# Spectral weights on two DMA queues: real parts from GpSimd, imaginary parts from ScalarE

## The edit

The real part of each chunk stays on GpSimd's queue and the imaginary part goes to ScalarE's. The waits of a transfer for the transfers of the chunk before are gone; what is left is the wait for the memory that a transfer overwrites. ScalarE issues the imaginary parts of chunks 0 and 1 between its copies of group 14 and its store of group 13, and those of chunks 2 and 3 after its last store and ahead of the negated copies.

```diff
+        def weights(k, part):
+            first = k * XS < MODES
+            x0 = k * XS if first else 2 * MODES - (k + 1) * XS
+            name = (("w1_re", "w1_im") if first else ("w2_re", "w2_im"))[part]
+            return a[name][:, :, x0:x0 + XS, :].rearrange("i o x y -> i o (x y)")
+
...
                     pool.wait_ge(h_done, 2 * (groups - BUFS + 2 * (k - 1)))
-                first = k * XS < MODES
-                x0 = k * XS if first else 2 * MODES - (k + 1) * XS
-                for part, name in enumerate(("w1_re", "w1_im") if first else ("w2_re", "w2_im")):
-                    if k >= 1:
-
-                        pool.wait_ge(w_in[2 * k + part - 2], 16)
-                    pool.dma_start(wts[k][C * part:C * part + C],
-                                   a[name][:, :, x0:x0 + XS, :].rearrange("i o x y -> i o (x y)")
-                                   ).then_inc(w_in[2 * k + part], 16)
+                pool.dma_start(wts[k][0:C], weights(k, 0)).then_inc(w_in[2 * k], 16)
...
             for g in range(groups):
                 if g + 1 < groups:
                     copy_projections(g + 1)
+                if g == groups - 3:
+                    for k in range(2):
+                        act.dma_start(wts[k][C:], weights(k, 1)).then_inc(w_in[2 * k + 1], 16)
                 store_spectrum(g)
+            for k in range(2, chunks):
+
+                act.wait_ge(h_done, 2 * (groups - BUFS + 2 * (k - 1)))
+                act.dma_start(wts[k][C:], weights(k, 1)).then_inc(w_in[2 * k + 1], 16)
             for b in range(batch):
                 act.wait_ge(modes_made, b + 1)
```

## The program it belongs to

```python
def _fno_layer(x, w1_re, w1_im, w2_re, w2_im, conv_w, conv_b, gn_w, gn_b):
    w1 = w1_re + 1j * w1_im          # each (64, 64, 16, 16)
    w2 = w2_re + 1j * w2_im
    x_ft = jnp.fft.rfft2(x, axes=(-2, -1))     # x: (16, 64, 256, 256)
    top = jnp.einsum('bixy,ioxy->boxy', x_ft[:, :, :MX, :MY], w1)
    bot = jnp.einsum('bixy,ioxy->boxy', x_ft[:, :, H - MX:, :MY], w2)
    ...
    x_spec = jnp.fft.irfft2(out_ft, s=(H, W), axes=(-2, -1))
    x_loc = jnp.einsum('oi,bixy->boxy', conv_w, x) + conv_b[None, :, None, None]
    h = jax.nn.gelu(x_spec + x_loc + x, approximate=False)
    ...                              # group normalisation, 32 groups
    return h * gn_w[None, :, None, None] + gn_b[None, :, None, None]

def _L1_conv_ref(x, w_r, w_i, w_j, w_k, T):
    f = fwht(fwht(x, axis=-1), axis=-2)
    f = jnp.einsum('oc,bchw->bohw', Wq, f)
    f = jnp.sign(f) * jnp.maximum(jnp.abs(f) - T, 0.0)
    y = ifwht(ifwht(f, axis=-1), axis=-2)
    return y + x
```

## The kernel as it stood

| | |
|---|---|
| median of 3 runs | 1137.1 us (1134.92, 1161.3, 1137.1) |
| profiled execution, slowest core | span 1149.3 us |
| spans of the 8 cores | 1136.6 to 1149.3 us |
| mean granted TensorE clock, die 0 and die 1 | 0.902 and 0.905 |
| busy share of the span: PE, PEld, DVE, ACT, POOL | 86%, 74%, 52%, 50%, 17% |
| weight transfers, issue to landing | 21.0 us (real), 22.5 us (imaginary) |
| first product of modes with weights | at 180.85 us |
| TensorE's last product of modes with weights ends | at 234.3 us |
| second part loads its first modes | from 238.70 us |

### Profiler output for the unedited kernel

One profiled execution on the slowest core, in us unless ns is written; L12 is line 12 of the kernel. 1 busy time (PEld: TensorE's weight loads), 2 busy tenths in 40 slices (PEclk: granted clock), 3 DMA queues, 4 the chain that ended last, 5 costly groups with the idle time before them and its releaser, 6 DMA issues.

```text
span 1149.3 us, 18480 instructions; the slowest of 8 cores (1136.6 to 1149.3 us)
## 1 busy us (share of the span) xinstructions
PE 983.3 (86%) x7876; PEld 846.9 (74%) x7876; DVE 601.3 (52%) x778; ACT 573.8 (50%) x699; POOL 197.0 (17%) x82
## 2 busy tenths in 40 slices
PE   3778803569969979999999999997997999999997
PEld 1333303456549979999999996556996999999997
DVE  0211111325545546676767687444564667676767
ACT  0212201227657635556666565557653556665654
POOL 0000111000000003223232343000001322323231
PEclk9999957779987877889999999998786889999999
DMA  8999999859969931333343457995981233334334
GB/s 227 293 273 269 235 203 198 174 119 205 207 139 233 246 107 58 127 110 135 126 139 124 136 158 185 209 206 141 238 225 36 94 128 116 138 124 135 127 132 147
DMA packets 87809, 190.28 MB, mean 166 GB/s; under 512 B 11152, under 2 KB 14640, under 8 KB 85680
## 3 DMA queue, kind: packets, MB, share of 16 engines
q1 hardware_dynamic: 77376, 170.87, 54.3%
q0 software_dynamic: 4224, 16.78, 7.4%
q10 hardware_dynamic: 6128, 1.45, 0.7%
HBM read 120.64 MB, written 68.44 MB: 165 GB/s over the span
## 4 chain that ended last, share of the span: by engine, by line
PE 55%; DMA 12%; ACT 5%; DVE 5%; issue 1%; SPq 1%; ACTq 0%; DVEq 0%
PE psum L711 19%; PE psum L745 10%; PE psum L729 10%; DMA normed<-image 6%; PE psum L718 6%; PE psum L661 6%; DMA over<-x 4%; ACT image L757 3%; PE psum L632 3%; PE psum L699 2%; DMA sign<-x 1%; ACT image L805 1%; DVE along_w L960 1%; ACT along_w L825 1%; DVE resid L987 1%
## 5 line engine op out<-in xcount | busy, mean ns | idle before, releaser
L863 POOL TENSOR_TENSOR over<-over,thr 128x1024 f32<-128x1024 f32 x62 | 164.9, 2660 | 730.9 <-ACT over L821 730.9
L711 PEld LDWEIGHTS psum<-wht_full,image 128*128 128x128 f32 x1024 | 231.5, 311 | 7.8 <-issue 4.6
L711 PE MATMUL psum<-wht_full,image 128*128 128x128 f32 x1024 | 229.2, 382 | 4.2 <-DVE image L944 4.2
L960 DVE TENSOR_TENSOR along_w<-psum,along_w 128x1024 fp32r<-128x1024 f32 x64 | 78.4, 1224 | 171.0 <-ACT along_w L825 171.0
L699 PE MATMUL psum<-mix,image 128*128 128x128 f32 x1024 | 144.2, 316 | 11.7 <-DVE image L944 6.6
L699 PEld LDWEIGHTS psum<-mix,image 128*128 128x128 f32 x1024 | 142.7, 230 | 12.9 <-DVE image L944 7.7
L745 PE MATMUL psum<-wht,along_h 128*128 128x256 f32 x1024 | 144.6, 296 | 7.0 <-DVE along_h L1000 7.0
L745 PEld LDWEIGHTS psum<-wht,along_h 128*128 128x128 f32 x1024 | 133.9, 205 | 8.4 <-DVE resid L987 6.7
L729 PE MATMUL psum<-wht,freq 128*128 128x256 f32 x1024 | 137.0, 289 | 0.0
L729 PEld LDWEIGHTS psum<-wht,freq 128*128 128x128 f32 x1024 | 131.3, 198 | 0.5 <-issue 0.4
L825 ACT ACTIVATE along_w<-psum 128x1024 fp32r<-128x1024 f32 x64 | 65.7, 1027 | 130.3 <-PE psum L711 130.3
(11 more groups left out here) (70 smaller groups left out, 1022.5 us busy)
## 6 DMA issues: line engine op xcount, KB each, us to landing
image<-x SPq DMA_DIRECT2D x16, 2048.0 KB, 28.1
resid<-normed SPq DMA_DIRECT2D x63, 512.0 KB, 3.7
y<-resid SPq DMA_DIRECT2D x63, 512.0 KB, 2.8
normed<-image SPq DMA_DIRECT2D x24, 1024.0 KB, 10.4
xin<-x SPq DMA_DIRECT2D x80, 256.0 KB, 7.3
image<-w_re POOLq DMA_DIRECT2D x4, 2048.0 KB, 21.0
image<-w_im POOLq DMA_DIRECT2D x4, 2048.0 KB, 22.5
over<-x SPq DMA_DIRECT2D x32, 256.0 KB, 7.4
```

Of the source, the lines that this page charges most:

```text
L711: mm = pe.matmul(psum[:, bank + o, at:at + P], mixed[:, 2 * t + f, 2 * i + o, :], k["wht_full"][:, 0, 0:P], start=True, stop=True)
L863: pool.tensor_tensor(both, both, k["thr"][:, :].unsqueeze(1).broadcast_to([P, 2, 2 * W]), ALU.subtract).then_inc(over_made, 1)
L960: dve.tensor_tensor(along_w[:, 1, :], psum_of("fwd_w"), along_w[:, 0, :].bitcast(FP32), ALU.subtract).then_inc(copied[slot], 1)
```

## On the chip

Slower: a run takes 1.6% more time than it did.

The changed kernel took 1158.24 us (median of 4 runs, 1155.88 to 1163.03) beside 1137.83 us for the kernel before. The ratio is 1.016, 95% interval 1.0101 to 1.0219: slower by 1.0 to 2.2%. The profiled execution has a span of 1157.1 us on its slowest core.

The account below looks back on a forecast made before the run. Input transform and mode products run in sequence under full DMA engines: stores land near 198 us, plus 19 and some 5, products start near 222, plus some 30, stage ends near 252 instead of 234.3, +18; total 1155 us, range 1141 to 1170.

Parts of the forecast that it names:

- Removing the waits brings next to nothing: GpSimd's weight transfers: bytes stay, so the removed waits between them give back about 2 us.
- Less than half of the engines for the imaginary parts: DMA engines before the stores land: real parts, in 4 KB packets, probably take more than half of them.
- Stores landing at about 198 us: Last spectrum stores, behind two imaginary parts in ScalarE's queue: 63 us from 135, so about 198.
- the 12.6 MB that the forecast counted: Bytes expected to move before the last stores land: nearly 12.6 MB at about 200 GB/s, 63 us.
- Five microseconds for holding the negated copies: ScalarE, held by its next two weight issues, runs the negated copy late: some 5 us before the products.
- the 19 taken from before: From the last loads of modes to the first product: 19 us, as in the kernel before.
- Products in 30 us behind a late start: Mode products: eight rows take 7.54 us, all 32 some 30, with all weights but the last landed at the start.
- the term +18 us: End of the mode products stage: near 252 us instead of 234.3.
- A cheaper hardware queue, the way to a faster kernel: ScalarE's queue moves weights at 273 GB/s against 197 and stores are not held: 11 us off 8.4 MB, 1126 us.
- Its other condition: For the faster outcome of 1126 us, the stores must not be held.
- Later stages only shift: Stages after the mode products start later but are otherwise unchanged; no size of their own given.

## Review

### Why the prediction was right, and which of its terms were off

The forecast was slower, 1155 us in a range of 1141 to 1170; measured were 1158.24 us, ratio 1.016. It put the loss in the first part: the last modes come back late because ScalarE's queue holds two weight transfers ahead of the last stores, the products start late, and 18 us are left at the end of that stage. That path is the one measured. The closeness of the total is in part luck: on the mean of the cores the stage lost 14.9 us, about 3 less than forecast, and the medians lie 20.4 us apart, some 5 more than the stage explains.

**Main cause.** ScalarE stood still for 49 us in its second issue of an imaginary part (133.55 to 182.64 us on the slowest core), and 9 us more in the store after it, with the last copies and spectrum stores of the transform behind it. The modes were read back 38.7 us later and the products started 36.0 us later; 14.4 us of that were left at the start of the second part. With one wait added to the kernel before that holds ScalarE for 47 us, and no transfer moved, the ratio was 1.0203 (1.0146 to 1.0261), so such a hold is enough for the whole loss. With the issues moved behind the stores the products started 22.4 us earlier than in the changed kernel, the second part 7.1 us earlier, and the ratio was still 1.0091 (1.0062 to 1.0119): about half of the loss goes with this hold. What is left goes with imaginary parts that arrive late, ScalarE's later issues and TensorE's pauses behind a late start, as told at the end of this part; their shares were not tested one by one.

**Removing the waits brings next to nothing: right.** The forecast allowed 2 us, and left them out of its sum. With all transfers on one queue and the waits gone the ratio was 0.9992. The DMA engines were full before (share 1.03 from 161 to 174 us) and GpSimd was held after three transfers anyway, so the waits had cost nothing.

**Less than half of the engines for the imaginary parts: right.** From 134 to 182 us real parts moved 8.14 MB and imaginary ones 1.73 MB. The forecast guessed this from the 4 KB packets of GpSimd's queue; imaginary parts went in packets of about 0.5 KB (1.73 MB in 3386). By the Trainium skill, "DMA: Bandwidth & Descriptors", section "Queues, rings and completion order", each DMA engine takes turns between its queues packet by packet. The trace agrees in direction and not in strict turns, if the packets of the profile are the same ones, which no run here shows: 3386 packets of ScalarE's queue went beside 2051 of GpSimd's, 1.65 to 1. With the real parts kept back until two imaginary ones had landed, the first hold fell from 49 to 9.9 us.

**Stores landing at about 198 us: right, though by another way than written.** The forecast put the stores in the queue behind 4.2 MB and let the engine be held as well. In the run the stores weren't in the queue at all: the last was issued at 197.44 us, and the reload followed it at 200.41. The size was right too: the 12.6 MB that the forecast counted had all landed at 197.3 us. With only one imaginary part ahead, the store behind it was itself held, for 48.33 us. Held engine and full queue are the same event here.

**Five microseconds for holding the negated copies: wrong.** The second pair of issues did hold ScalarE, for 9.48 us, but until 207.3 us, and the last modes weren't back before 211.8. The term was zero on this path. Reload to first product took 16.5 us instead of the 19 taken from before. With these two terms the forecast started the products at 222 us; they started at 216.88.

**Products in 30 us behind a late start: right.** They took 31.8 us instead of 53.5. Two limits ended together before. The last weights landed at 226.7 us (issued at 207.01, 19.7 us to land), and TensorE, which had paused for 23.1 us with the releaser "issue" while the DMA engines were full, had the first 24 mode rows done at 226.3. Behind a start at 216.88 us both had nearly run out. This is why 36 us of delay cost 14.4. The forecast named the first limit (nearly all weights have landed by then) and not the pauses. These probably decide about smaller delays: with the imaginary parts behind the stores or on SyncE's queue the products started only 11 and 15 us later than before, with the engines still full, and the second part started 8 and 12 us later. With the old 53.5 us behind its start at 222 us the forecast would have been 41 us, 3.6% slower. The stage was forecast to end near 252 us and ended at 248.63, so the term +18 us was measured as 14.4 on the slowest cores and 14.9 on the mean of eight.

**A cheaper hardware queue, the way to a faster kernel: refuted.** From 110 to 255 us ScalarE's queue used 34.3% of the engines for 8.60 MB and GpSimd's 28.2% for 8.39 MB: 49.7 against 40.9 us of all 16 engines, or 173 against 205 GB/s. The imaginary parts became dearer, about 8 us of engine time, where the forecast's other way hoped to save 11 us (its own rates, 273 and 197 GB/s, give 12). Its other condition failed as well: the store behind the weights was held, for 8.92 us.

**Later stages only shift: supported, not proven.** The second part took 906.4 us on the mean of the cores before and 899.5 after, at mean granted clocks of about 0.90 and 0.92 over the whole executions. Over all runs it went with the clock: 892.5 us on the core with 0.932, 914.3 on one with 0.883. Whether the rest of the difference between 14.9 us of shift and the measured 1.0 to 2.2% (11 to 25 us) is more than scatter isn't settled.

No placement of the second queue gave a gain: from SyncE behind the reloads the ratio was 1.0075, from ScalarE behind the stores 1.0091, and as changed but with the real parts kept back until two imaginary ones had landed 1.0034 (0.9993 to 1.0074). In the first two the modes were ready at about 188 us on the slowest core and the first product waited some 9 us for the imaginary part of its chunk, while real parts of later chunks had gone ahead. From there TensorE paused about 17 us in total (means of 8 cores), nearly all of it while the DMA engines were full, and ended 17 us after the last weights had landed, where the kernel before ended 9 us after. With the issues behind the stores part of these 17 us was TensorE waiting for ScalarE, which stood in its issues (6.33 us on the slowest core). The Trainium skill, "DMA: Bandwidth & Descriptors", section "Issuing engines are not separate DMA queues", says that transfers of all issuing engines share the same 16 DMA engines, and that issuing from several saves only the time of issuing, which is usually small beside the transfer. The first half agrees: from 134 to 182 us the two queues together took 104.7% of the same 16 engines. The second doesn't hold here, where one issue took 48.47 us of a compute engine and its transfer 63.2 us from issue to landing.

### What to carry to other kernels

A second queue added nothing where the DMA share was already about 1; it only changed the order of arrival and who was held. Before pricing a delay, look for everything that holds the end of the stage, and for when it runs out: a start 36 us late cost 14 us here, and one 15 us late, with the DMA engines still full, cost 12. Large transfers in small pieces are not issued from an engine that has work on the critical path behind them: look in the timeline at how long its DMA issues last, and put the stores and copies that others wait for ahead. Where a product needs two transfers, keep both in one queue, chunk by chunk, or one of them runs ahead for nothing.

### What was not expected of the hardware

- A load of 2 MB in segments of 512 B on ScalarE's queue is accepted in about 0.6 us, and the next issue on that queue is held, whatever its size: 48.47 us for another such load, 48.33 us for a store of 33 KB, 9.2 and 9.6 us where the queue had the engines nearly alone. In nearly all holds of this kind the issue was accepted 3 to 8 us before the load ahead of it had landed (4.7 and 3.2 us in the two long ones). The exception is the later pair of issues where the real parts stood behind two imaginary ones: there five cores were let go 17 to 28 us before that landing, and one 10 us. SyncE's queue held like ScalarE's (four such issues took 42.63 us).
- GpSimd's queue took three such transfers at once and then held GpSimd for 17.3 us and 8 to 11 us at a time.
- TensorE paused 5 to 6 us between blocks of 128 products while the DMA engines were full, with no semaphore to wait for, and 0.2 us when they were free (with the imaginary parts from SyncE: 5.68 us before 225.81 us, 0.25 us before 244.92). The first 254 products of the kernel before ran without a pause. That its instructions come through the same DMA engines would explain it. The trace fits this: the queue q8, of the kind `instruction`, moves one packet of 16 KB in each of the four long pauses of the kernel before, at 190.11, 200.00, 209.75 and 219.48 us, each taking 1.4 us, and the products go on at 193.20, 202.78, 212.54 and 222.40. No run tested it by a change.
